# Joining two attentions, moving two maxima to TensorE, and freeing an expert slot earlier

### Which function is being tuned?

```python
x = x + tanh(g_xattn[0]) * xattn0(ln(x), ctx, key_mask)   # stage 0
x = x + tanh(g_ffn[0])   * ternary_ffn(ln(x))             # stage 1
x = x + tanh(g_xattn[1]) * xattn1_causal(ln(x), ctx)      # stage 2
x = x + tanh(g_ffn[1])   * qat_lora_ffn(ln(x))            # stage 3
x = x + tanh(g_xattn[2]) * xattn2_relative(ln(x), ctx)    # stage 4
x = x + tanh(g_ffn[2])   * routed_lora_ffn(ln(x))         # stage 5
x = x + tanh(g_xattn[3]) * xattn3(ln(x), ctx, mask)       # stage 6
x = x + tanh(g_ffn[3])   * expert_choice_moe(ln(x))       # stage 7
# qat_lora_ffn: scale = max|W| / 127 over all of W; W is rounded to that scale
# expert_choice_moe: 32 experts, each takes 8 tokens of each sample,
#   merged = sum of token * weight;  o = gelu([merged, 1] @ w1[e]) @ w2[e];  scattered back
```

### Which lines change?

Step 8 of stage 0 is no longer run by itself: its finishing of sample 7 is done in step 0 of stage 2 (`ends`, `earlier`). The two maxima over partitions go from GpSimd to TensorE and VectorE: a transpose, a reduction, and a product with ones (`maxima`). The attention buffers are laid out in another order, and the groups of stage 7 lie behind them, so the tenth expert slot covers only buffers that are free when stage 6 has added its output; it is filled then. The load of expert 31 is issued as two halves, w1 and w2.

```diff
-            for k in range(NB + 1):   # first_pool
-                if k == 5:
-                    for i in range(2):
-                        pool.wait_ge(S["amax_ready"], i + 1)
-                        pool.partition_all_reduce(amax[:, 2 + i:3 + i], amax[:, i:i + 1], P, RMAX).then_inc(S["set_red"], 1)
...
+        def maxima(pe, k):
+            if k == MAXIMA_AT:
+                pe.wait_ge(S["v_ready"], projected_by(k))
+                pe.wait_ge(S["tern_added"], shown(k - 2))
+                pe.wait_ge(S["lora_kept"], LORA_PAIRS)
+                pe.wait_ge(S["amax_ready"], 2)
+                pe.transpose(ps[0:2, 6, 0:P], amax[:, 0:2], ident[:, :]).then_inc(S["set_red"], 1)
+            if k == MAXIMA_AT + 1:
+                pe.wait_ge(S["v_ready"], projected_by(k))
+                pe.wait_ge(S["tern_added"], shown(k - 2))
+                pe.wait_ge(S["amax_ready"], 4)
+                pe.matmul(ps[:, 6, 0:2], ones[0:2, :], am_any[0:2, :], start=True, stop=True).then_inc(S["set_red"], 1)
...
+            if (st, b) == (0, MAXIMA_AT):          # side_work_dve, MAXIMA_AT = 6
+                dve.wait_ge(S["set_red"], 1)
+                dve.tensor_reduce(amax[0:2, 2:3], ps[0:2, 6, 0:P], AX.X, ALU.max).then_inc(S["amax_ready"], 1)
+                dve.wait_ge(S["amax_ready"], 3)
+                dve.tensor_scalar(am_any[0:2, :], ident[0:2, 0:2], amax[0:2, 2:3], None, ALU.mult).then_inc(S["amax_ready"], 1)
+            if (st, b) == (0, MAXIMA_AT + 1):
+                dve.wait_ge(S["set_red"], 2)
+                dve_then(dve, dve.tensor_scalar(amax[:, 4:6], ps[:, 6, 0:2], 1.0 / QB, None, ALU.mult))
+                dve.reciprocal(amax[:, 6:8], amax[:, 4:6]).then_inc(S["scale_ready"], 2)
...
+                ends, m = (own, b - 1) if exists(b - 1) else (earlier if b == 0 else (), NB - 1)
...
-                if exists(b - 1):                  # in a step of TensorE; VectorE in the same way
-                    weigh(b - 1, o)
+                if ends:
+                    ends[0](m, o)
...
+                if st != 0:
+                    steps[st](NG if st in GROUPED else NB, 0)
...
             elif e == len(slots) - 1:              # load_expert
-                sp.wait_ge(S["mg_ready"], NG)
+                sp.wait_ge(S["x_added"], at(7, 0))
...
+            if e == NE - 1:
+                sp.dma_start(slots[i][:, 0:KT * FE], A["experts"][e][:, 0:KT * FE]).then_inc(expert_loaded[i], 16)
+                sp.dma_start(slots[i][:, KT * FE:EXPERT], A["experts"][e][:, KT * FE:EXPERT]).then_inc(last_loaded, 16)
+                return
```

More of the change, by code:

```diff
@@ L48, in flamingo_program @@
     ALU, ACT, AX = mybir.AluOpType, mybir.ActivationFunctionType, mybir.AxisListType
-    RMAX = bass.bass_isa.ReduceOp.max
     NB = A["x"].shape[1]
@@ L191, in scope @@
                 return [sb(*t, stack=stack) for t in tensors]
-        (xn, xcT, qm, kT, probs, on, oT, nm, e0, rec, mix, headT, mix2, mix3,
+        (xn, xcT, qm, kT, on, oT, headT, probs, nm, e0, rec, mix, mix2, mix3,
          t_xn, t_tokens, t_bn6, t_mv, t_veps, t_rstd, f_tokens, f_in, f_top, f_ix, f_ixf, f_e, f_s, f_w, f_r, fz, fzT) = scope(
             ("xn", [P, 2, D]), ("xcT", [P, 2, KT, P]), ("qm", [P, 2, 2, KT, P]), ("kT", [P, 2, KT, P]),
-            ("probs", [P, 2, H * P]), ("on", [P, 2, D]), ("oT", [P, 2, KT, P]),
+            ("on", [P, 2, D]), ("oT", [P, 2, KT, P]), ("headT", [P, 4 * P]), ("probs", [P, 2, H * P]),
             ("nm", [P, 2, H]), ("e0", [P, 2, H]),
-            ("rec", [P, 2, H]), ("mix", [P, H, HD + 1]),
-            ("headT", [P, 4 * P]), ("mix2", [P, D]), ("mix3", [P, D]),
+            ("rec", [P, 2, H]), ("mix", [P, H, HD + 1]), ("mix2", [P, D]), ("mix3", [P, D]),
             ("t_xn", [P, 2, D]), ("t_tokens", [P, 2, KT, P], bf16), ("t_bn6", [P, 2, 6]), ("t_mv", [P, 2, 2]),
@@ L208, in flamingo_program @@
         qu, qz = scope(("before_qu", [P, 4, D]), ("qu", [P, 2, KT, P]), ("qz", [P, SB]))[1:]
-        GROUPS_N, TURNED_AT = 2 * GROUP * D, 4 * D + 6 * KT * P + H * P
+        GROUPS_N, TURNED_AT = 2 * GROUP * D, EXPERT + H * P
         gx, _, gxT, hid = scope(("gx", [P, 2, GROUP, D]), ("between", [P, TURNED_AT - GROUPS_N]),
                                 ("gxT", [P, 2, KT, GROUP * P]), ("hid", [P, FT, GROUP * P]))
-        MERGED_N, AFTER_AT = KT * (NE * NB + CT - NB), TURNED_AT + 2 * KT * GROUP * P + 5 * D + 96 + H * (HD + 1) + 4 * P
-        rest = AFTER_AT - (TURNED_AT + NB * D + 12 + MERGED_N + PARTS_KEPT * D)
-        groups_slot, lg, pe_, o_all, top, sm, merged, o_part, _, after_slot = scope(
+        GROUPS_AT = EXPERT + 2 * H * P - GROUP * D
+        groups_slot, lg, pe_, o_all, top, sm, _, groups_7, after_slot = scope(
             ("groups_slot", [P, EXPERT]), ("lg", [P, 2, P]), ("pe_", [P, 2, P]), ("o_all", [P, NB, D]),
-            ("top", [P, 8]), ("sm", [P, 4]), ("merged", [P, KT, NE * NB + CT - NB]), ("o_part", [P, PARTS_KEPT, D]),
-            ("after_part", [P, rest]), ("after_slot", [P, EXPERT]))
-        assert EXPERT + 4 * P == TURNED_AT and EXPERT >= GROUPS_N
+            ("top", [P, 8]), ("sm", [P, 4]), ("before_groups", [P, GROUPS_AT - EXPERT - 4 * P - NB * D - 12]),
+            ("groups_7", [P, 2, GROUP, D]), ("after_slot", [P, EXPERT]))
+        gx_of = {3: [gx[:, s, :, :] for s in range(2)], 7: [groups_7[:, 1 - s, :, :] for s in range(2)]}
+        turned_7 = o_all[:, :, :].rearrange("p b d -> p (b d)").rearrange("p (s k n) -> p s k n", s=2, k=KT)
+        gxT_of = {3: gxT[:, :, :, :], 7: turned_7}
+        o_part = groups_7[:, 0, :, :]
+        merged = tiled(groups_7[:, 1, :, :].rearrange("p j d -> p (j d)")[:, 0:KT * (NE * NB + CT - NB)], KT)
+        assert PARTS_KEPT == GROUP
+        last_nm, last_rec = [wide[:, EXPERT + 2 * H * i:EXPERT + 2 * H * (i + 1)].rearrange("p (s h) -> p s h", s=2)
+                             for i in range(2)]
         HIDDEN_N = 2 * FE // TILES
@@ L254, in flamingo_program @@
         MOVES = {"act": range(0, 2), "pool": range(2, TILES)}
+        last_loaded = sem("last_loaded")
         mk_moved = sem("mk_moved")
@@ L360, in projected_by @@
         def projected_by(k):
-            return min(k + 2, NB) if k < NB else k + 1
+            return min(k + 2, NB) if k < NB else k + 2
         VEPS, RSTD, NORMED, QUANTISED, BIASED = 1, 2, 3, 6, 7
@@ L570, in tern_product @@
             pe.wait_ge(S["tern_copied"], m + 1)
-            pe.wait_ge(S["v_ready"], k + 1 if k <= NB else k)
+            pe.wait_ge(S["v_ready"], k + 1)
             wait(pe, S["lora_kept"], shown(k - 2, LORA_PAIRS))
@@ L684, in side_work_dve @@
                    .then_inc(S["amax_ready"], 1)
-            if st == 0 and b == 7:
-                for i in range(2):
[L687 to L690, removed]
+            if (st, b) == (0, MAXIMA_AT):
[7 more added lines that the diff above has]
+                dve.reciprocal(amax[:, 6:8], amax[:, 4:6]).then_inc(S["scale_ready"], 2)
             if st == 2 and 0 <= b < 3:
@@ L777, in keep_lora @@
                .then_inc(S["lora_kept"], 1)
-        VALUE_BIAS_AT = NB + 2
+        MAXIMA_AT, VALUE_BIAS_AT = 6, NB + 2
+        def maxima(pe, k):
[10 more added lines that the diff above has]
+                pe.matmul(ps[:, 6, 0:2], ones[0:2, :], am_any[0:2, :], start=True, stop=True).then_inc(S["set_red"], 1)
         def value_bias(pe):
@@ L811, in prepare_pe @@
                 weights_in(pe, 7)
-        SET_DVE_ALL = 4 + 2 + 4 + 6 + KT
+        SET_DVE_ALL = 4 + 1 + 4 + 6 + KT
         def head(i):
@@ L832, in flamingo_program, with attention_pe @@
         KEY_TILES, VALUES = {0: KT, 1: 1, 3: KT}, {0: D, 1: HD, 3: D}
-        def attention_pe(pe, a):
+        def attention_pe(pe, a, earlier=()):
             st = 2 * a
@@ L850, in transpose_in @@
                 elif a == 1:
-                    pe.wait_ge(S["x_added"], NB - 1 if m == 0 else NB)
+                    pe.wait_ge(S["x_added"], NB - 1 + m // 2)
                 elif a == 3 and m == 0:
@@ L880, in project_k @@
                 if a < 2:
-                    wait(pe, S["tern_copied"], shown(m - 3) if a == 0 else shown(NB - 2 + m))
+                    wait(pe, S["tern_copied"], shown(m - 3) if a == 0 else shown(NB - 3 + max(m, 1)))
                 elif m < 2:
@@ L895, in project_v @@
                 if a < 2:
-                    k = m - 1 if a == 0 else NB + m
+                    k = NB * a + m - 1
                     if a == 0 and m == 0:
@@ L900, in project_v @@
                     wait(pe, S["lora_kept"], shown(k - 2, LORA_PAIRS))
+                    if a == 1:
+                        pe.wait_ge(S["set_dve"], 4 + 1)
                     if k > VALUE_BIAS_AT:
@@ L959, in weigh @@
                     if b != NB - 2:
-                        pe.wait_ge(S["xT_ready"], b + 3 - (b == NB - 1))
+                        pe.wait_ge(S["xT_ready"], b + 3)
                     last = pe.matmul(ps[:, 4, 0:H * (HD + 1)], later_k[:, :], v1[:, s, :, 0:HD + 1],
@@ L986, in step @@
                 o = 1 - s
```

(90 more changed lines are left out.)

### What does the profiler show before the change?

How to read it: one execution, slowest core, us unless ns; L and a number is a source line. 1 busy time by engine, 2 the same in 40 slices (tenths; PEclk the granted TensorE clock), 3 DMA queues, 4 the chain that set the end, 5 groups by cost and what they waited for, 6 DMA issues and landing times.

```text
span 738.7 us, 16266 instructions; the slowest of 8 cores (726.6 to 738.7 us)
## 1 busy us (share of the span) xinstructions
PE 620.9 (84%) x6550; PEld 451.3 (61%) x6550; DVE 399.0 (54%) x941; ACT 277.4 (38%) x524; POOL 244.9 (33%) x347
## 2 busy tenths in 40 slices
PE   6999896898988999899998978989977975565657
PEld 5777774676865658777776767777856432222224
DVE  2778883587875212677766847786764321111112
ACT  1545543146544223445454423465553221111110
POOL 2165347313853312334343424221014431111111
PEclk9999998599998999999999988999998995677768
DMA  7990000000030000000000008700050999999981
GB/s 217 278 317 5 1 2 0 1 2 1 1 115 1 0 1 0 2 3 2 2 3 2 4 1 270 302 1 3 1 228 14 320 342 349 344 346 348 335 302 65
DMA packets 12074, 83.66 MB, mean 113 GB/s; under 512 B 3392, under 2 KB 4800, under 8 KB 7360
## 3 DMA queue, kind: packets, MB, share of 16 engines
q1 hardware_dynamic: 8128, 80.65, 32.1%
q0 software_dynamic: 2560, 1.06, 0.6%
q10 hardware_dynamic: 1312, 0.92, 0.5%
HBM read 79.99 MB, written 1.05 MB: 110 GB/s over the span
## 4 chain that ended last, share of the span: by engine, by line
PE 51%; DMA 18%; DVE 14%; issue 9%; ACT 5%; POOL 3%; ACTq 0%; DVEq 0%; POOLq 0%
DMA weights_early<-in_experts 10%; DMA expert_slot<-in_experts 6%; PE ps L1311 4%; PE ps L868 4%; PE ps L1869 4%; PE ps L1858 4%; PE ps L932 4%; PE ps L940 4%; DVE nm L1148 3%; PE ps L981 3%; DVE probs L1153 2%; PE ps L2082 2%; PE ps L1257 2%; ACT wide L1456 2%; PE ps L2101 2%
## 5 line engine op out<-in xcount | busy, mean ns | idle before, releaser
L2184 DVE COPY o_part<-ps 128x256 f32<-128x256 f32 x32 | 13.6, 425 | 118.6 <-PE ps L2101 116.3
L2050 POOL DMA_DIRECT2D o_all<-o_part x64 | 32.1, 506 | 121.7 <-DVE o_part L2184 121.5
L1148 DVE TENSOR_REDUCE nm<-ps 128x8 f32<-128x1024 f32 x48 | 58.5, 1219 | 18.2 <-PE ps L932 18.1
L932 PEld LDWEIGHTS ps<-kT,qm 32*128 32x128 f32 x768 | 48.4, 192 | 21.6 <-issue 21.6
L1153 DVE TENSOR_TENSOR probs<-ps,nm 128x1024 f32<-128x1024 f32 x48 | 58.8, 1224 | 1.7
L932 PE MATMUL ps<-kT,qm 32*128 32x128 f32 x768 | 57.8, 290 | 0.0
L940 PE MATMUL ps<-const,probs 128*128 128x128 f32 x384 | 53.1, 285 | 4.6 <-ACT probs L1057 4.5
L302 POOL TENSOR_TENSOR veps<-mv,const 128x1 f32<-128x1 f32 x48 | 11.0, 229 | 137.5 <-DVE mv L297 130.0
L1057 ACT ACTIVATE probs<-probs 128x1024 f32<-128x1024 f32 x48 | 49.7, 1056 | 15.1 <-DVE probs L1153 15.0
L940 PEld LDWEIGHTS ps<-const,probs 128*128 128x128 f32 x384 | 45.9, 147 | 8.4 <-ACT probs L1057 7.0
L1110 ACT COPY probs<-ps 128x1024 f32<-128x1024 f32 x48 | 47.9, 1027 | 7.4 <-PE ps L940 7.0
(11 more groups left out here) (276 smaller groups left out, 1425.9 us busy)
## 6 DMA issues: line engine op xcount, KB each, us to landing
weights_early<-in_experts SPq DMA_DIRECT2D x12, 2048.0 KB, 27.3
expert_slot<-in_experts SPq DMA_DIRECT2D x8, 2048.0 KB, 41.0
wide<-in_experts SPq DMA_DIRECT2D x3, 2048.0 KB, 35.4
weights_mid<-in_experts SPq DMA_DIRECT2D x3, 2048.0 KB, 37.4
after_slot<-in_experts SPq DMA_DIRECT2D x3, 2048.0 KB, 41.5
groups_slot<-in_experts SPq DMA_DIRECT2D x3, 2048.0 KB, 45.3
weights_early<-in_weights SPq DMA_DIRECT2D x1, 2377.5 KB, 25.8
weights_early<-in_weights SPq DMA_DIRECT2D x1, 2180.0 KB, 17.2
```

The lines of the kernel that those rows point to most:

```text
L932: last = pe.matmul(ps[:, g, j * P:(j + 1) * P], qm[rows, s, j % 2, j // 2, :], kT[rows, s, j // 2 % KEY_TILES[a], :], start=False, stop=Tr ...
L1148: dve.tensor_reduce(most, scores, AX.X, ALU.max).then_inc(S["max_done"], 1)
L2050: eng.dma_start(o_all[CT * t + e:CT * t + e + 1, :, :], o_part[CT * t:CT * t + NB, i:i + 1, :])\
```

### What were the times without the change?

| what | value |
|---|---|
| time, median of 3 runs | 739.15 us (737.65 to 744.13) |
| profiled execution: its own time, span of its slowest core | 741.97 us, 738.7 us |
| TensorE busy | 620.9 us (84%) |
| VectorE busy | 399.0 us (54%) |
| ScalarE busy | 277.4 us (38%) |
| GpSimd busy | 244.9 us (33%) |
| read from HBM | 79.99 MB |
| chain that ended last: TensorE, DMA, VectorE, issue | 51%, 18%, 14%, 9% |

### Faster or slower?

The kernel now needs 1.2% less time.

The changed kernel took 733.85 us (median of 9 runs, 732.56 to 735.53), the kernel before 741.81 us in the same sessions (737.65 to 748.19): a ratio of 0.9877, 95% interval 0.9852 to 0.9903. In some executions the cores of one die run at a lower clock and the time is some per cent longer; the ratios are worked out from executions without this, and not as quotients of the medians. The span of the slowest core is 731.9 us in place of 738.7.

What follows compares the result with a forecast made beforehand. TensorE was taken to set the pace where the change acts, slowed by a hole in GpSimd; afterwards VectorE would be as full. Sum: 739 - 17 - 1.5 = about 720.5 us; predicted 721 us, range 714 to 729.

Steps and rivals of the forecast that it cites:

- The hole: Before the second attention: GpSimd issues nothing for 7.05 us after the all-reduces, delaying token work and slowing TensorE; moving the maxima removes it.
- The joining: First attention's lone last step: finishing the last sample inside the second attention's first step keeps TensorE fed; no separate size given.
- 44 us become about 27, 17 us less: From first attention's end into the second: 23.3 us of VectorE work plus 3 to 4 us of waits replace 44 us.
- Losses behind the stretch: Stages after the two attentions meet: the forecast's sum has no term for time lost there.
- The early slot and the split load: Expert loads: tenth expert loading during routing leaves 1 us saved, splitting the last load at most 1 more; 1.5 us in the sum.
- The way to 745 us: Round trips for the maxima starve TensorE in both steps touched, 6.2 of 15 us, and the clock falls; chance of slower 0.02.

### Why the direction was right and the size was not

The main cause of the gain is the hole in GpSimd. Ahead of the two all-reduces over partitions it issued nothing for 5.61 us and behind them for 7.05 us; TensorE waited 4.5 us for the tokens behind them, and its clock fell to half. The first of the two gaps, in the chain of waits of the kernel before:

```profile
100.41 5.61 issue
```

With the maxima moved to TensorE alone, the stretch from the last output but one of the first attention to the first of the second fell from 40.9 to 34.2 us on the mean core; with the attentions joined alone and the all-reduces kept, only to 39.5. With both it was 30.0 to 31.5 us. The gain is less than half of the forecast because that stretch became 9.4 us shorter and not 17, and because the stages behind it took some 5 us back. (The forecast of 721 us also started from 739, the median of three runs; nine runs give 741.81.)

A rule that may bear on the hole stands in the Trainium skill, GPSIMD Engine Reference, section Instruction dispatch: the first call to a freshly loaded kernel costs about 6 us more, with no visible instruction. The gaps of 5.61 and 7.05 us are near it in size; that they are such loads no row here shows.

- **The hole: right.** The prediction had GpSimd's pause and the clock behind it as what slows TensorE. Moving the maxima took away the pause and TensorE's wait of 4.5 us, and half clock in the stretch went from 16.6 to 6.8 us on the mean core (5.5 with the joining too). It did not take all of the half clock away.
- **The joining: right, and the smaller part.** On top of the moved maxima it took the stretch from 34.2 to about 30.5 us. With the hole left in, it gained 1.4 us.
- **"44 us become about 27, 17 us less": the step that failed.** The prediction took the work of TensorE and VectorE in 44 us of one core (23.2 and 23.3 us), at full clock throughout, and added 3 to 4 us of waits. First, the term was read from one core, one of the two with the most half clock: 23.9 us from the sixth output of the first attention to the second of the next, where the mean of eight cores was 16.6. The stretch fell by 14.3 us between the slowest cores (43.3 to 29.0) but by 9.4 on the mean of eight (40.9 to 31.5). Second, TensorE's work was put a little too low. Between the two outputs the kernel before has 21.91 us of busy TensorE at half clock and 13.23 at full, 24.2 us when the first are halved; a changed core that kept its clock was busy 25.5 us with as many products (256 for 257), where VectorE was busy 20.7. The waits that are left, 3.5 us, are as forecast:

```profile
117.68:146.64 28.96, 25.45 (x256) 20.26 (x257) 20.70 (x41) 13.25 (x26) 15.36 (x18) 1.00 0.01 1
```

Third, the clock still fell: five of eight cores were at half clock for 6.8 to 10.2 us here, at 32.1 to 33.6 us in place of 29.0. In a second profile of the same kernel it was one of eight.

- **Losses behind the stretch: not foreseen.** The prediction put them at nothing. Stage 4, the third attention, whose instructions the change leaves alone, went from 175.0 to 178.4 us on the mean core, since TensorE spent 10.2 us of it at half clock in place of 5.1 and stopped once for about 1 us; on the slowest cores it went from 177.6 to 183.0. One step of the second attention, which took over a product of the ternary layer, and what follows to the end of stage 3 cost 1.9 us. The mean span: -9.4 for the stretch, -0.1 beside it, +1.9, +3.3 for stage 4, -0.6 for stage 6 and the routing, -2.2 for the experts, together -7.0 (the terms are rounded); measured, 732.5 to 725.5.
- **The early slot and the split load: the reasoning right, the size open.** The prediction gave them 1.5 us, because a further load waits for the first expert. The tenth expert was asked for ahead of the routing, but the next load was asked for at 570.08 us, when the first expert was done at 570.02. Side by side the kernels with and without both took 732.71 and 733.12 us, which neither shows 1.5 us nor rules it out. From the first product of the experts to the end, the mean core took 163.2 to 163.9 us in the three profiles with both parts and 163.8 to 166.1 in the five without.
- **The way to 745 us did not come.** For that the round trips for the maxima would have had to starve TensorE; they cost it waits of 0.3 and 0.2 us.

Why stage 4 is at half clock more often is answered in part. The increase lies in its last 40 us: on the mean core half clock ahead of 138 us into it went from 3.4 to 2.1 us, and behind that from 1.7 to 8.1. Between the two stands a stop of TensorE, 142 to 146 us into the stage, for 0.7 to 1.5 us and for nothing that the profile shows. In the five profiles of kernels with the maxima on TensorE and nothing added, 39 of 40 cores have it at the same group of products, and on all 39 the clock falls 1.7 to 19 us after it, for 9.0 us in the mean. In the other three (before, joined alone, and changed with twenty small products on TensorE some 300 us earlier) no core has it; 8 of these 24 stop for 0.4 to 0.75 us at a later product. Of the 24 and the one left over 10 fall there, for 2.7 us in the mean. What stops TensorE there, no run shows. It is not the new layout, since the kernel with the maxima alone has the old one; and that small products far ahead of it removed it speaks against the work of stage 4 itself. No run takes away the stop and nothing else, so that it brings the clock down is likely and not shown. The falls ahead of it, at 96 to 98 and 132 to 134 us into the stage, come in kernels of every kind, and why a core has them or not stays open.

In one session of four profiles (the maxima alone, the joining alone, both without slot and split, small products added), moreover, every core ran at a granted clock of 0.81 for 6 to 15 us from about 230 to 245 us on, which no other profile here shows; they ran on another chip than the two later ones. So the ratios of that session (0.9929 for the kernel that gave 0.9870 later) are compared within it only.

### What carries over to other kernels?

Look for stretches in which an engine issues nothing around a custom instruction: 0.72 us of work stood between gaps of 5.61 and 7.05 us here, and the price was paid by TensorE, in a wait and then in the clock. Before a term is worked out from half clock, read the same stretch on all cores; the slowest core of the kernel before had 23.9 us of it where the mean was 16.6. When a stage that was left alone becomes slower, look there for an engine that stops for nothing shown. And before a buffer is freed earlier, ask what the load after that one waits for.

### What was not expected of the hardware?

- TensorE fell to half clock although its longest wait nearby was 1.3 us: five of eight cores at 121 to 125 us, one of eight in a second profile of the same kernel.
- TensorE stopped for about 1 us in the middle of a group of products, waiting for nothing that the profile shows, on 39 of 40 cores of five profiles and on none of 24 in three others.
- In a stage whose instructions the change leaves alone, the clock moved the time by 10 us between cores: 172.5 us with no half clock, 183.0 us with 20.5 us of it, about 0.5 us for each us.
- The joined step's 10.2 us at half clock cost 4.6 us (33.6 in place of 29.0).
